# Expert outputs scattered to one row per pick and combined in token order

### Which function is being tuned?

```python
x = x + tanh(g_xattn[0]) * xattn(layernorm(x), ctx_1024, ...)      # x1 in the kernel
# then, with xf = layernorm(x1):
probs = softmax(xf @ Wg); vals, idx = top_k(probs, 2)
w = vals / (sum(vals, axis=-1) + 1e-09)
for k in range(2):
    oh = one_hot(idx[:, k], E)
    pos = cumsum(oh, axis=0) - 1 + counts[None, :]
    keep = (oh == 1) & (pos < 256)
    counts = counts + sum(keep, axis=0)
    combine = combine + w[:, k][:, None] * keep
for e in range(8):
    h = gelu(xf @ W1[e] + b1[e])
    out = out + combine[:, e][:, None] * (h @ W2[e] + b2[e])
x = x1 + tanh(g_ffn[0]) * out
```

### Which lines change?

The scatter writes plainly, to a table `picks` in DRAM that has one row for each pick of each token (row 2 * token + which pick) and rows behind those for empty slots; no two slots share a row, so no scatter waits for another. The table is filled with zeros ahead, for picks that were dropped. All 16 gathers are issued first. After all scatters have landed the table is read back in 8 chunks of 2 token tiles; ScalarE weighs the second picks, VectorE weighs the first ones and adds x1 and then the second part, and each chunk is stored to `out`. x1 is not stored by itself any more, the gathered rows are 512 bytes instead of 544, tokens lie partition by partition in both tables, and the bias is added without a weight. In routing, second picks of an expert fill its slots from the end backwards, in place of after the count of first picks; two tables of slots are built and joined.

```diff
+    tokens = nc.dram_tensor("tokens", (1 + N, D), F32, kind="Internal").ap()
+    token_rows = tokens[1:1 + N, :].rearrange("(p t) d -> p t d", p=P)
+
+    picks = nc.dram_tensor("picks", (PICKS + SLOT_TILES * P, D), F32, kind="Internal").ap()
+    pick_rows = picks[0:PICKS, :].rearrange("(p t k) d -> p t k d", p=P, k=TOP_K)
...
-                sp.wait_ge(comb_ready, b1)
+                ts = slice(b0 * TB, b1 * TB)
                 sp.wait_ge(x2_ready, b1)
-                sp.dma_start(x2_rows[1 + b0 * S:1 + b1 * S, :].rearrange("(t p) d -> p t d", p=P),
-                             rows[:, b0 * TB:b1 * TB, :]).then_inc(rows_stored, 16)
+                sp.dma_start(token_rows[:, ts, :], rows[:, ts, :]).then_inc(rows_stored, 16)
...
             sp.wait_ge(zeros_ready, 1)
-            sp.dma_start(x2_rows[0:1, :], zeros[0:1, 0:ROW]).then_inc(pads_stored, 16)
-            sp.dma_start(out[0:PAD, :].rearrange("(t p) d -> p t d", p=P),
-                         zeros[:, 0:PAD // P * D].rearrange("p (t d) -> p t d", d=D)).then_inc(pads_stored, 16)
-
-            for b in range(B):
-                ts = slice(b * TB, (b + 1) * TB)
-                sp.wait_ge(x1_ready, b + 1)
-                sp.dma_start(out[PAD + b * S:PAD + (b + 1) * S, :].rearrange("(t p) d -> p t d", p=P),
-                             x1[:, ts, :]).then_inc(x1_stored, 16)
+            sp.dma_start(tokens[0:1, :], zeros[0:1, 0:D]).then_inc(pads_stored, 16)
+            for t0 in range(0, T, 4):
+                sp.dma_start(pick_rows[:, t0:t0 + 4, :, :].rearrange("p t k d -> p (t k d)"),
+                             zeros[:, :]).then_inc(picks_zeroed, 16)
             for b0, b1 in ROUTE_GROUPS:
                 store_rows(b0, b1)
-            sp.wait_ge(x1_stored, 16 * B)
-            sp.wait_ge(pads_stored, 32)
+
+            def load_picks(c):
+                ts = slice(c * CT, (c + 1) * CT)
+                sp.dma_start(picked_y[:, ts, :, :], pick_rows[:, ts, :, :]).then_inc(picked_loaded[c], 16)
+
+            def store_out(c):
+                ts = slice(c * CT, (c + 1) * CT)
+                sp.wait_ge(result_ready, c + 1)
+                sp.dma_start(out[PAD + c * CT * P:PAD + (c + 1) * CT * P, :].rearrange("(t p) d -> p t d", p=P),
+                             result[:, ts, :]).then_inc(out_stored, 16)
+
             sp.wait_ge(scattered, 16 * SLOT_TILES)
+            for c in range(CHUNKS):
+                load_picks(c)
+            for c in range(CHUNKS):
+                store_out(c)
+            sp.wait_ge(out_stored, 16 * CHUNKS)
...
-                k = 4 * i
                 pool.wait_ge(w_rec_ready, i + 1)
                 pool.tensor_tensor(w_top[:, ts, 0], w_den[:, ts], tgates[:, 1:2].broadcast_to([P, n]),
                                    ALU.mult).then_inc(weight_step, 1)
-                pool.wait_ge(weight_step, k + 1)
-                pool.tensor_tensor(w_top[:, ts, 1], w_top[:, ts, 0], top_exp[:, ts, 1], ALU.mult).then_inc(weight_step, 1)
-                pool.tensor_tensor(comb0[:, ts, :], onehot[:, ts, 0, :], w_top[:, ts, 0:1].broadcast_to([P, n, E]),
-                                   ALU.mult).then_inc(weight_step, 1)
-                pool.wait_ge(weight_step, k + 3)
-                pool.tensor_tensor(comb1[:, ts, :], onehot[:, ts, 1, :], w_top[:, ts, 1:2].broadcast_to([P, n, E]),
-                                   ALU.mult).then_inc(weight_step, 1)
-                pool.wait_ge(weight_step, k + 4)
-                pool.tensor_tensor(rows[:, ts, D:ROW], comb0[:, ts, :], comb1[:, ts, :], ALU.add)\
-                    .then_inc(comb_ready, b1 - b0)
+                pool.wait_ge(weight_step, i + 1)
+                pool.tensor_tensor(w_top[:, ts, 1], w_top[:, ts, 0], top_exp[:, ts, 1], ALU.mult).then_inc(weights_ready, 1)
...
-                pool.indirect_dma_start(out=xe[:, j, :], out_offset=None, in_=x2_rows[:, :],
+                pool.indirect_dma_start(out=xe[:, j, :], out_offset=None, in_=tokens[:, :],
                                         in_offset=bass.IndirectOffsetOnAxis(ap=gather_at[:, j:j + 1], axis=0))\
                     .then_inc(gathered[j // ST], 16)
 
-
-            AHEAD = SLOT_TILES // 2 + 1
-            GATHERS_AFTER = (2, 2, 2, 1)
-            gathers_done = AHEAD
-
             pool.wait_ge(rows_stored, 16 * len(ROUTE_GROUPS))
-            pool.wait_ge(pads_stored, 32)
+            pool.wait_ge(pads_stored, 16)
             pool.wait_ge(gather_at_ready, 1)
-            for j in range(AHEAD):
+            for j in range(SLOT_TILES):
                 gather(j)
             pool.wait_ge(scatter_at_ready, 1)
-            pool.wait_ge(x1_stored, 16 * B)
+            pool.wait_ge(picks_zeroed, 16 * (T // 4))
             for e in range(E):
                 pool.wait_ge(ys_ready, e + 1)
-                if e:
-                    pool.wait_ge(scattered, 16 * ST * e)
-                for j in range(e * ST, (e + 1) * ST):
-                    pool.indirect_dma_start(out=out[:, :],
+                for h in range(ST):
+                    j = e * ST + h
+                    pool.indirect_dma_start(out=picks[:, :],
                                             out_offset=bass.IndirectOffsetOnAxis(ap=scatter_at[:, j:j + 1], axis=0),
-                                            in_=ys[:, e % 2, j % ST, :], in_offset=None,
-                                            compute_op=ALU.add).then_inc(scattered, 16)
-                if e < len(GATHERS_AFTER):
-                    for j in range(gathers_done, gathers_done + GATHERS_AFTER[e]):
-                        gather(j)
-                    gathers_done += GATHERS_AFTER[e]
-            assert gathers_done == SLOT_TILES
+                                            in_=ys[:, e, h, :], in_offset=None).then_inc(scattered, 16)
...
-                act.wait_ge(gathered[e], 16 * ST)
-                if e == 0:
-                    act.wait_ge(b2_loaded, 16)
-                if e >= 2:
-                    act.wait_ge(ys_ready, e - 1)
-                for h in range(ST):
-                    last = act.activation(weighed_b2[:, e % 2, h, :], b2_all[:, e, :], ACT.Copy,
-                                          scale=xe[:, e * ST + h, D + e:D + e + 1])
-                last.then_inc(weighed_b2_ready, 1)
+            def weigh_second(c):
+                act.wait_ge(picked_loaded[c], 16)
+                if c == 0:
+                    act.wait_ge(weights_ready, len(ROUTE_GROUPS))
+                for t in range(c * CT, (c + 1) * CT):
+                    last = act.activation(second_part[:, t, :], picked_y[:, t, 1, :], ACT.Copy, scale=w_top[:, t, 1:2])
+                last.then_inc(second_ready, 1)
+
+            for c in range(CHUNKS):
+                weigh_second(c)
...
-            pe.matmul(kept_ps, ones[:, :], hot[:, B - 1, 0, 0:E], start=True, stop=False)
-            pe.matmul(kept_ps, ones[:, :], hot[:, B - 1, 1, 0:E], start=False, stop=False)
             pe.wait_ge(before_ready, B - 1)
-            pe.matmul(kept_ps, ones[:, :], before[:, B - 1, 0:E], start=False, stop=True).then_inc(kept_psum, 1)
             pe.matmul(cum_ps, tri[:, :], onehot[:, :, :, :].rearrange("p t k e -> p (t k e)"), start=True, stop=False)
             pe.matmul(by_batch(cum_ps), ones[:, :], before[:, 0:B, :].unsqueeze(2).broadcast_to([P, B, TB, TOP_K * E]),
                       start=False, stop=False)
-            pe.matmul(by_batch(cum_ps)[:, :, 1, :], ones[:, :], hot[:, :, 0, :], start=False, stop=False)
-            pe.wait_ge(kept_ready, 1)
-            pe.matmul(cum_ps.rearrange("p (t k e) -> p t k e", t=T, k=TOP_K)[:, :, 1, :], ones[0:1, :],
-                      kept[0:1, :].unsqueeze(1).broadcast_to([1, T, E]), start=False, stop=True).then_inc(cum_psum, 1)
+            pe.matmul(by_batch(cum_ps)[:, :, 1, :], ones[:, :], hot[:, :, 0, :], start=False,
+                      stop=True).then_inc(cum_psum, 1)
...
+            by_pick = pos[:, :].rearrange("p (t k) -> p t k", k=TOP_K)
             dve.wait_ge(route_step, n_pos)
+            n_slot = chain(dve.tensor_scalar(by_pick[:, :, 1], by_pick[:, :, 1], -1.0, float(CAPACITY + 1), ALU.mult, ALU.add))
...
-            dve.tensor_copy(gather_at[:, :], table_ps).then_inc(gather_at_ready, 1)
-
-            n_empty = chain(dve.tensor_scalar(empty[:, :], table_ps, 0.0, None, ALU.is_equal))
+            n_second = chain(dve.tensor_scalar(second[:, :], table_ps[0], 0.0, None, ALU.is_equal))
+            dve.wait_ge(route_step, n_second)
+            n_second_row = chain(dve.tensor_tensor(second_row[:, :], second[:, :], table_ps[1], ALU.mult))
+            dve.wait_ge(route_step, n_second_row)
+            dve.tensor_tensor(gather_at[:, :], second_row[:, :], table_ps[0], ALU.add).then_inc(gather_at_ready, 1)
+
+            dve.wait_ge(gather_at_ready, 1)
+            n_empty = chain(dve.tensor_scalar(empty[:, :], gather_at[:, :], 0.0, None, ALU.is_equal))
```

(102 more changed lines are left out.)

### What did one profiled run look like?

One profiled execution on the slowest core, in us unless ns is written; L12 is line 12 of the kernel. 1 busy time (PEld: TensorE's weight loads), 2 busy tenths in 40 slices (PEclk: granted clock), 3 DMA queues, 4 the chain that ended last, 5 costly groups with the idle time before them and its releaser, 6 DMA issues.

```text
span 120.0 us, 1861 instructions
## 1 busy us (share of the span) xinstructions
PE 86.7 (72%) x563; PEld 65.8 (55%) x563; DVE 51.0 (43%) x228; ACT 54.8 (46%) x136; POOL 77.8 (65%) x125
## 2 busy tenths in 40 slices
PE   4599998699999899784997999995919199000000
PEld 1248654478799887633336988893819097000000
DVE  0058999757889979489201313213021212020000
ACT  0376795966999785450002476447250607000000
POOL 7535999932955578751367787777878581818280
PEclk9999999999999999999589999999999999955555
DMA  2999999931111121065112114223233322222222
GB/s 60 259 307 371 344 332 333 334 95 46 49 46 44 46 88 47 3 186 157 34 46 68 48 46 39 51 24 66 27 45 45 45 22 22 22 22 22 22 22 22
DMA packets 16074, 11.73 MB, mean 98 GB/s; under 512 B 1217, under 2 KB 14146, under 8 KB 16066
## 3 DMA queue, kind: packets, MB, share of 16 engines
q1 hardware_dynamic: 12674, 9.00, 24.7%
q0 software_dynamic: 2816, 2.16, 13.2%
q10 hardware_dynamic: 576, 0.46, 1.7%
HBM read 8.28 MB, written 3.34 MB: 97 GB/s over the span
## 4 chain that ended last, share of the span: by engine, by line
POOL 26%; PE 22%; DMA 19%; issue 12%; DVE 11%; ACT 4%; POOLq 2%; SPq 1%; DVEq 0%
POOL out L414 12%; DMA out<-ys,scatter_at 11%; DMA x_in<-in_x 6%; PE bank L743 5%; PE bank L725 5%; PE bank L627 4%; POOL frac L305 4%; POOL xe L393 3%; POOL rstd L293 3%; PE bank L616 3%; PE bank L605 2%; DMA xe<-x_rows,gather_at 2%; ACT probs L482 2%; POOLq L53 2%; DVE x L811 2%
## 5 line engine op out<-in xcount | busy, mean ns | idle before, releaser
L414 POOL DMA_INDIRECT out<-ys,scatter_at x16 | 25.3, 1580 | 12.2 <-DVE ys L975 6.4
L531 ACT ACTIVATE hid<-bank,keys_in 128x256 f32<-128x256 f32 x32 | 13.2, 470 | 30.5 <-PE bank L725 30.4
L393 POOL DMA_INDIRECT xe<-x_rows,gather_at x16 | 15.8, 988 | 8.9 <-DMA x_rows<-rows 4.3
L975 DVE SCALAR_TENSOR_TENSOR ys<-bank,xe,weighed_b 128x128 f32<-128x128 f32 x16 | 4.9, 346 | 26.6 <-DMA out<-ys,scatter_at 21.9
L743 PE MATMUL bank<-w,hid 128*128 128x128 f32 x128 | 16.0, 278 | 0.2 <-ACT hid L531 0.2
L725 PE MATMUL bank<-xeT,w 128*128 128x256 f32 x64 | 15.2, 380 | 0.6 <-DVE xeT L966 0.6
L743 PEld LDWEIGHTS bank<-w,hid 128*128 128x128 f32 x128 | 14.9, 192 | 1.3 <-issue 1.0
L587 PE MATMUL bank<-warm_up,ones 128*128 128x128 f16 (+1 forms) x72 | 14.2, 335 | 1.5 <-POOL warm_up L267 1.5
L725 PEld LDWEIGHTS bank<-xeT,w 128*128 128x128 f32 x64 | 11.5, 190 | 2.1 <-issue 0.8
L587 PEld LDWEIGHTS bank<-warm_up,ones 128*128 128x128 f16 x72 | 6.5, 113 | 5.8 <-issue 2.7
L966 DVE COPY xeT<-bank 128x256 f32<-128x256 f32 x8 | 3.4, 425 | 14.2 <-PE bank L715 14.2
(11 more groups left out here) (116 smaller groups left out, 162.6 us busy)
## 6 DMA issues: line engine op xcount, KB each, us to landing
w<-in_W SPq DMA_DIRECT2D x4, 512.0 KB, 7.7
w<-in_W SPq DMA_DIRECT2D x8, 256.0 KB, 7.0
x_rows<-rows SPq DMA_DIRECT2D x2, 544.0 KB, 3.4
x_in<-in_x SPq DMA_DIRECT2D x4, 256.0 KB, 7.1
out<-x SPq DMA_DIRECT2D x8, 128.0 KB, 1.8
yT<-in_ctxT SPq DMA_DIRECT2D x3, 256.0 KB, 7.3
b_all<-in_b SPq DMA_DIRECT2D x1, 512.0 KB, 8.0
yT<-in_ctxT ACTq DMA_DIRECT2D x1, 256.0 KB, 4.5
```

The source lines that it names most:

```text
L393: pool.indirect_dma_start(out=xe[:, j, :], out_offset=None, in_=x2_rows[:, :], in_offset=bass.IndirectOffsetOnAxis(ap=gather_at[:, j:j + 1 ...
L414: pool.indirect_dma_start(out=out[:, :], out_offset=bass.IndirectOffsetOnAxis(ap=scatter_at[:, j:j + 1], axis=0), in_=ys[:, e % 2, j % ST, ...
L531: last = act.activation(hid[:, e % 2, c, :], up_bank[e % 2][c // 2][:, c % 2 * CAPACITY:(c % 2 + 1) * CAPACITY], ACT.Gelu_apprx_tanh, bias ...
```

### What were the times without the change?

| What | Value |
|---|---|
| Time, median of 3 runs | 121.96 us (121.63 to 122.64) |
| Profiled execution, its span | 120.0 us |
| Busy PE / DVE / ACT / POOL | 86.7 / 51.0 / 54.8 / 77.8 us |
| First gather starts | 58.88 us |
| First scatter starts, after nine gathers | 70.43 us |
| First scatters of the last three experts start | 101.62, 107.46, 113.37 us |
| Last scatter starts | 115.23 us |
| Scatter from its start to landing, median | 3.3 us |
| Stage of loads at the start, moved | 330 to 371 GB/s |

### What was predicted before the run?

The prediction took GpSimd as the bound: gathers end at 79.1 us, the last scatter lands at 100.8, and read-back, weighing and store bring the span to 115.7 against 120.0. It forecast 117.7 us, range 114.5 to 122.0.

### Faster or slower?

New time over old: 0.9587, so faster.

The changed kernel takes 117.35 us (median of 4, 117.03 to 117.72), beside 122.3 us (median of 4) for the kernel before in the same session: ratio 0.9587, 95% interval 0.952 to 0.9654, faster. The profiled execution has a span of 115.2 us against 120.0.

The account below looks back on a forecast made before the run.

Parts of the forecast that it names:

- GpSimd sets the end, not TensorE: Expert part: scatters are held by GpSimd at 1.28 us each, not by TensorE; the sixteenth starts at 98.3 us.
- The first gather: Start of the expert part: the first gather waits less for the row store and starts at about 58.6 us instead of 58.88.
- the experts' work end at 96.5: TensorE in the expert part: starts its first expert at about 64 us, needs 3.9 us each, has the last at 96.5.
- The price of the plain scatter: GpSimd's scatters: likely a gather's 988 ns plus 0.3 us issue; if instead 1.58 us, about 127 us in all.
- The landing, put at a gather's 2.5: End of the sixteenth scatter: lands 2.5 us after its start, as a gather does, at 100.8 us.
- The waits of the kernel before: Kernel before, after its gathers: each expert's scatter pair waits for the previous landing, so last pairs start 5.9 us apart.
- The part behind the scatters: Read-back, weighing, addition and store after the last landing: all new on the path, from 100.8 to 115.7 us.
- The first 256 KB of picks: First read-back load after the last scatter: lands some 2.3 us later.
- the loads, put at 350 GB/s: Other read-back loads: about 0.75 us each, hidden by VectorE's 1.15 us per chunk, 9.2 us for eight, to 112.3.
- The last store and the end: Tail after VectorE's last chunk: last store 1.9 us, the end 1.5 us, to a span of 115.7 us.
- Gathers first: GpSimd before the scatters: all 16 gathers go first at 1.28 us each and end at 79.1 us.
- The sum: Whole kernel: last landing at 100.8 us, span 115.7 against 120.0, so 4.3 us less, 117.7 us.

### Why was the prediction right, and which of its terms were off?

**The main cause.** The kernel became faster because GpSimd's sixteenth scatter landed 17.2 us earlier, at 101.3 instead of 118.5 us of the span, and the new read-back, weighing and store behind it took 12.4 us of that again. The earlier landing has two causes. First, a plain indirect scatter of 64 KB costs GpSimd 0.97 us and lands 2.2 us after its start; the adding one costs 1.56 to 1.58 us and lands after 3.3. With addition put back into the changed kernel alone it took 126.58 us, 9.2 more than its 117.35. Second, the scatters wait for none before: with only the waits put back it took 128.27 us, 10.9 more. With all gathers first, either one lost makes the change a loss against 122 us. The two overlap, so these prices don't add up to 17.2. The kernel before with plain scatters, its waits kept and the sums left out, took 110.48 us; its last landing came 47.7 us after the first gather instead of 59.6. The changed kernel with the gathers in their old places, so without the waits as well, needed 42.5. On that path the plain scatter gives 12.0 us and the missing waits 5.2. The changed kernel itself needed 42.7, as the gain from the order of its gathers went into a slower first expert, told below.

**GpSimd sets the end, not TensorE.** This was forecast and is nearly so. The first gather started at 58.62, where the forecast had 58.6. In the changed kernel 14 scatters follow each other 1.28 us apart, but the fifteenth waited for the last expert, which was not foreseen. Whole lines of GpSimd's timeline (start, duration, idle before and its releaser):

```profile
94.28 0.97 POOL L419 DMA_INDIRECT picks<-ys,scatter_at  x1 [0.30 <-issue]
95.56 0.97 POOL L419 DMA_INDIRECT picks<-ys,scatter_at  x1 [0.30 <-issue]
97.83 0.96 POOL L419 DMA_INDIRECT picks<-ys,scatter_at  x1 [1.30 <-DVE ys L976]
99.10 0.97 POOL L419 DMA_INDIRECT picks<-ys,scatter_at  x1 [0.30 <-issue]
```

The prediction let the experts' work end at 96.5 and said that scatters aren't held by it. The margin was thin by its own figures, as the fifteenth scatter was to start at 79.1 + 14 x 1.28 = 97.0; and eight experts of its 3.9 us from 64 on would have ended at 95.2, so 1.3 us of the 96.5 had no source given. The work ended at 97.1, and its output was ready at 97.55, when GpSimd had been free since 96.53. The reason lies at the stage's start, in TensorE's timeline, the first-layer matmuls of the first and third expert:

```profile
63.73 3.02 PE L720 MATMUL bank<-xeT,w 128*128 128x256 f32 x8 [0.61 <-DVE xeT L970]
...
73.11 1.89 PE L720 MATMUL bank<-xeT,w 128*128 128x256 f32 x8
```

The same eight matmuls took 3.02 us there and 1.89 later; the granted clock was 0.50 from 65 to 67 us, which is the 1.2 GHz level, and 1.00, the 2.4 GHz level, from 69 us on. TensorE had stood idle for 1.9 us ahead of the first gathered rows. The cost at the end is 97.83 - 96.83 = 1.0 us. In the run without the part behind the scatters the clock was at its full level from 63 to 69 us. Its last experts' output came at 96.46 + 0.42 = 96.88, and the fifteenth scatter, at 97.56, followed the fourteenth at the usual 1.28 us:

```profile
96.46 0.42 DVE L975 TENSOR_TENSOR ys<-bank,b_all 128x256 f32<-128x256 f32 x1 [3.54 <-PE bank L737]
...
96.28 0.97 POOL L420 DMA_INDIRECT picks<-ys,scatter_at  x1 [0.30 <-issue]
97.56 0.97 POOL L420 DMA_INDIRECT picks<-ys,scatter_at  x1 [0.30 <-issue]
```

Why the clock was low in one execution is not settled: in the run with the gathers in their old places the same idle stretch of 1.9 us was followed by the full clock.

**The price of the plain scatter.** The forecast took it from the gather, 0.99 us and 0.3 of issue, a step that no row of the kernel before showed; it was called likely, and it came true. It measured 0.97 and 0.3. The landing, put at a gather's 2.5, was 2.2. The Trainium skill, page "DMA: Bandwidth & Descriptors", section "Anatomy of one DMA — SWDGE (gpsimd) path", gives a fit of about 2.0 us and the bytes over 436 GB/s for a DMA that GpSimd issues, by which 64 KB take an estimated 2.15 us. The trace's 2.2 for the plain scatter agrees with it; a gather of the same bytes took 2.5, and the adding scatter 3.3. The traces show a part of what the addition costs. With it alone put back, the 16 scatters' rows went in 2048 packets of 512 bytes, one for each row, instead of 256 packets of eight rows, and the packets of GpSimd's queue took 12.6% of 123.7 us on 16 DMA engines, 249 us, instead of 5.7% of 115.2, 105 us. That is an estimated 0.56 us more for each scatter on each engine, and with the 0.58 us more on GpSimd it comes to the 1.1 us by which the landing is later. Why the adding form costs GpSimd itself more is not shown.

**The waits of the kernel before.** The last pairs start 5.9 us apart, as the prediction read it. The start of the last pair, in GpSimd's timeline of the kernel before:

```profile
109.32 1.56 POOL L414 DMA_INDIRECT out<-ys,scatter_at  x1 [0.30 <-issue]
113.37 1.55 POOL L414 DMA_INDIRECT out<-ys,scatter_at  x1 [2.50 <-DMA out<-ys,scatter_at]
115.23 1.56 POOL L414 DMA_INDIRECT out<-ys,scatter_at  x1 [0.30 <-issue]
```

Both experts of a token could add to one row, and the same page of the Trainium skill, section "Rules for kernel authors", says that a write that lands between the read and the write of an accumulating DMA is lost, so that one has to wait for the earlier one's semaphore. No run here took the waits from adding scatters to shared rows. One row per pick removes the need, and the changed kernel shows it with no landing among the scatters' releasers.

**The part behind the scatters.** It was forecast as 14.9 us from the last landing (100.8) to the end (115.7) and took 13.9. Its terms were off in both directions. The first 256 KB of picks took 3.1 us to land instead of 2.3. VectorE needed 0.98 us per chunk instead of 1.15, but the loads, put at 350 GB/s, moved at 278 to 319 and were not all hidden as forecast: the third chunk came only at 106.8, which left VectorE idle for 0.2 us and ScalarE, whose part VectorE then waited for, for 0.9. From the first landing to the last addition it was 8.6 us instead of 9.2. The last store and the end took 2.2 us instead of 3.4. VectorE's lines for the third chunk and the last:

```profile
106.84 0.61 DVE L990 SCALAR_TENSOR_TENSOR yT<-picked_y,w_top,x 128x128 f32<-128x128 f32 x2 [0.21 <-DMA picked_y<-picks]
...
112.55 0.42 DVE L998 TENSOR_TENSOR x_in<-yT,qT 128x256 f32<-128x256 f32 x1
```

That this part is paid in full was right: left out, the time fell by 12.8 us, to 104.55.

**Gathers first.** The forecast counted them at 1.28 us each, ending at 79.1; the first scatter started at 78.93. That order is at most a small part of the gain. With the old order in the changed kernel it took 118.37 us; the two times' intervals overlap. One trace of each puts the worth at about 0.9 us: from the first gather to the last scatter's start it was 40.33 us with the old order and 39.45 with gathers first, where both had the full clock in the expert stage, and with the old order TensorE waited twice 0.69 us for late gathered rows. In the kernel before, gathers first alone made 129.32 us, 7.4 more, because there they had lain in the waits.

**The sum.** The forecast landing of the last scatter was 0.5 us too early and the part behind it 1.0 us too long; together they gave 115.7 us of span for 115.2. So the mechanism was right, but that the time came within 0.4 us is in part luck: the wait for the last expert (1.0 us, not foreseen) and the first load (0.8 us too short) were made up by a landing 0.3 us, chunks 0.6 us and an end 1.2 us too long.

### What carries over to other kernels?

Before a scatter with addition, ask what it costs beside a plain one and what it forces to wait; here it was 0.6 us of GpSimd and 1.1 us of landing for each 64 KB, plus a full landing for each pair, and one row per writer saved more than its combine cost. The combine as written here starts only after the last landing, so it is paid in full, and its 12.8 us took back most of the 17 won; starting it earlier or moving fewer bytes was not tried. Work that fills waits is free only while the waits exist: the same seven gathers were worth 7.4 us in their places with the waits, and without them their place was worth about 0.9 us the other way round. For the same reason a wait has no fixed price: with plain scatters it was 10.9 us with nothing to fill it and 5.2 us with the gathers in between.

### What did the runs show that was not expected?

An adding scatter costs GpSimd 1.55 us also when all its rows are distinct and no other scatter writes them, beside 0.97 for the plain one of the same size: the price is that of the form of the transfer and not of a conflict. The adding scatter moved each row of 512 bytes in a packet of its own, where the plain one moved eight rows in a packet. And of two executions with the same pause of 1.9 us before the first expert, the changed kernel's had the lower clock as that expert worked (granted 0.50 from 65 to 67 us), which made its first eight matmuls take 3.02 us; in the other, with the gathers in their old places, they took 1.97.
